# Attention rows stored as turned quarters: VectorE instead of TensorE prepares the output projection's input

## What was changed

Attention chunks are stored in another layout, `attn_quarters`: for each tile of 128 tokens a 128x128 square whose row is (quarter of channels, token within its group of 32) and whose column is (group of 32 tokens, channel within its quarter). A store now takes eight DMAs of 32 partitions with pieces of 128 bytes. A square loaded as it is and passed through one VectorE transpose of 32x32 blocks is the turned attention tile, so TensorE's 32 transposes and ScalarE's 32 copies of them are gone; `turn_attention` on VectorE takes their place. `attn_cur` has four buffers instead of two. In the drain it follows the items "HT"; in step n of the shared loop it comes behind the norm chain of front n+4. "HX" of tile 2 moves to the end of the list, behind the last "RC".

GpSimd's second reading of x starts at the output copy of the fourth attention chunk (`s_oe`). The third group of tiles is chosen in steps 24 and 25 instead of 25 and 26, its ranks and slots come in step 25 instead of 27, and in a step with both the choice stands ahead of the slots. In steps 28 and 29 the parts 0 and 1 of the choice stand ahead of `turn`. At the end of the shared and of the routed loop the last `move` is halved: ScalarE takes 8 blocks, VectorE (`last_move`) the other 8, and TensorE waits for both.

```diff
-          25: ((2, 0),), 26: ((2, 1), (2, 2))}
+          24: ((2, 0), (2, 1)), 25: ((2, 2),)}
 CHOOSE_FIRST = {28: 3, 29: 4}
-COUNT_AT = {12: 0, 20: 1, 27: 2, 28: 3, 29: 4}
+COUNT_AT = {12: 0, 20: 1, 25: 2, 28: 3, 29: 4}
...
-             ("HX", 0, 4), ("HX", 1, 3), ("HF", 3, 2), ("HX", 2, 1)]
+             ("HX", 0, 4), ("HX", 1, 3), ("HF", 3, 2)]
+    plan.append(("HX", 2))
...
-        attn_rows = dram("attn_rows", [T, C])
+        attn_quarters = dram("attn_quarters", [NT, P, P])
...
+        N_ST = QP * G * HD // QW
...
+        NAC = 4
+        attn_cur = sb("attn_cur", [P, NAC, C])
...
+        attn_store = attn_quarters.rearrange("t (i a) (g b) -> g a t i b", i=QP, g=QP)
...
-            def load_attn(n, k):
-
-                if k >= 2:
-                    wait_apart(sp, s_to, n - 1)
-                sp.dma_start(attn_cur[:, k % 2, :], rows(attn_rows, n)).then_inc(s_ac[k % 2], 16)
+            def load_attn(n):
+
+                if n >= NAC:
+                    sp.wait_ge(s_toe, n - NAC + 1)
+                sp.dma_start(attn_cur[:, n % NAC, :], attn_quarters[n]).then_inc(s_ac[n % NAC], 16)
...
-                    sp.dma_start(attn_tiles[:, t0:t0 + CT, w0:w0 + G * HD],
-                                 n_sb[n % 2].rearrange("p t j d -> p t (j d)")).then_inc(s_ast[n % 2], 16)
+                    i0, i1 = w0 // QW, (w0 + G * HD) // QW
+                    for g in range(QP):
+                        for i in range(i0, i1):
+                            sp.dma_start(attn_store[g][:, t0:t0 + CT, i, :],
+                                         n_sb[n % 2].rearrange("p t j d -> p t (j d)")[g * QW:(g + 1) * QW, :, (i - i0) * QW:(i - i0 + 1) * QW]
+                                         ).then_inc(s_ast[n % 2], 16)
...
-                            sp.wait_ge(s_ast[i], 16 * NG * QC // 2)
-                        load_attn(0, 0)
-                        load_attn(1, 1)
+                            sp.wait_ge(s_ast[i], 16 * N_ST * NG * QC // 2)
+                        for k in range(NAC):
+                            load_attn(k)
 
                 if item[0] == "HT" and item[1] >= 1:
-                    load_attn(item[1] + 1, item[1] + 1)
+                    load_attn(item[1] + NAC - 1)
...
-                if k < NT - LEAD - 2:
-                    load_attn(n + LEAD + 2, k + LEAD + 2)
+                if n < NT - LEAD - NAC:
+                    load_attn(n + LEAD + NAC)
...
-            pool.wait_ge(s_vout, NCH)
+            pool.wait_ge(s_oe, QC)
...
-                if item[0] == "HT":
-                    k = item[1]
-                    act.wait_ge(s_to, k + 1)
-                    if k >= 2:
-                        act.wait_ge(s_op, k - 1)
-                    nc.scalar.copy(attn_t[:, k % 2, :], psum[:, k % NA, HP:]).then_inc(s_toe, 1)
...
+                def move(n, k, last=False):
...
-                    for dst, src in quarter_blocks(k):
+                    for dst, src in quarter_blocks(k, range(QP // 2) if last else range(QP)):
...
-                move(count - 1, count - 1)
+                move(count - 1, count - 1, True)
...
-                if item[0] == "HT":
+                if item[0] == "HF":
                     k = item[1]
                     if k == 0:
                         pe.wait_ge(s_ar, n_a)
                     if k >= NA:
                         pe.wait_ge(s_x1, k - NA + 1)
-                    pe.wait_ge(s_ac[k % 2], 16 * (k // 2 + 1))
-                    nc.tensor.transpose(psum[:, k % NA, HP:], attn_cur[:, k % 2, :], ident).then_inc(s_to, 1)
...
-                    nc.tensor.transpose(psum[:, 0, HP:], attn_cur[:, k % 2, :], ident).then_inc(s_to, 1)
...
-                    if shared and k < count - LEAD - 1:
-                        turn(n + LEAD + 1, k + LEAD + 1)
...
+                pe.wait_ge(ss["last_half"], 1)
...
-                pe.wait_ge(s_toe, turns)
...
+            def turn_attention(n):
+
+                dve.wait_ge(s_ac[n % NAC], 16 * (n // NAC + 1))
+                if n >= 2:
+                    dve.wait_ge(s_op, n - 1)
+                nc.vector.transpose(attn_t[:, n % 2, :], attn_cur[:, n % NAC, :]).then_inc(s_toe, 1)
...
+                if item[0] == "HT":
+                    turn_attention(item[1])
...
+                def last_move(n, k):
+                    dve.wait_ge(ss["at"], n + 1)
+                    dve.wait_ge(ss["dn"], n - 1)
+                    for dst, src in quarter_blocks(k, range(QP // 2, QP)):
+                        i = nc.vector.tensor_copy(dst, src)
+                    i.then_inc(ss["last_half"], 1)
...
+                    if isinstance(n, int) and n == count - 1:
+                        last_move(n, k)
...
+                    if n < count - LEAD - 1:
+                        turn_attention(n + LEAD + 1)
                     first = CHOOSE_FIRST.get(n)
                     if first is not None:
+                        for part in range(2):
+                            choose(first, part)
                         if n + LEAD - 1 < count:
                             turn(n + LEAD - 1, n + LEAD - 1)
-                        for part in range(3):
-                            choose(first, part)
+                        choose(first, 2)
...
+                    if n == count - 1:
+                        last_move(n, n)
                     if first is None and n + LEAD - 1 < count:
                         turn(n + LEAD - 1, n + LEAD - 1)
+                    for g, part in CHOOSE.get(n, ()):
+                        choose(g, part)
                     if first is None and n in COUNT_AT:
                         slots(COUNT_AT[n])
-                    for g, part in CHOOSE.get(n, ()):
-                        choose(g, part)
```

More of the change, by code:

```diff
@@ L401, in pipe @@
         def pipe(tag):
-            names = ("xg_ready", "xt", "xte", "up", "silu", "a", "at", "ate", "dn", "ye", "rows_0", "rows_1",
+            names = ("xg_ready", "xt", "xte", "up", "silu", "a", "at", "ate", "last_half", "dn", "ye", "rows_0", "rows_1",
                      "stored_0", "stored_1")
@@ L407, in program @@
         s_xr = [sem(f"x_row_loaded_{i}") for i in range(XR)]
-        s_ac = [sem(f"attention_tile_loaded_{i}") for i in range(2)]
-        s_to, s_toe = sem("attention_tile_transposed"), sem("attention_tile_t_ready")
+        s_ac = [sem(f"attention_tile_loaded_{i}") for i in range(NAC)]
+        s_toe = sem("attention_tile_t_ready")
         s_op, s_x1 = sem("out_projected"), sem("x1_ready")
@@ L437, in program, with quarter_blocks @@
         used_x = lambda n: 16 * (n // XR)
-        def quarter_blocks(k):
-            for g in range(QP):
+        def quarter_blocks(k, groups=range(QP)):
+            for g in groups:
                 for q in range(QP):
@@ L588, in _ @@
             for i in range(2):
-                sp.wait_ge(s_ast[i], 16 * NS // 2)
+                sp.wait_ge(s_ast[i], 16 * N_ST * NS // 2)
             def load_row(n, k):
@@ L851, in experts @@
             def experts(ss, count, u):
-                def move(n, k):
+                def move(n, k, last=False):
                     act.wait_ge(ss["at"], n + 1)
@@ L872, in step @@
                         move(n - 1, k - 1)
-                    if ss is sh and k < count - LEAD - 1:
-                        to_copy(n + LEAD + 1, k + LEAD + 1)
                     act.wait_ge(ss["up"], n + 1)
@@ L1132, in last_logits, with ranks @@
                 i.then_inc(s_gate, 1)
-            def ranks(g, turns):
+            def ranks(g):
                 t0, m = GROUPS[g]
                 pe.wait_ge(s_sel, g + 1)
-                pe.wait_ge(s_toe, turns)
                 if g >= 1:
```

21 lines of the change are left out of this document (3 added, 18 removed).

## The program it belongs to

```python
x = x + attention(layernorm(x))     # 8 heads of 16, causal, scores from gelu'd, rotated q and k;
                                    # v = ckv @ CV_w.T + b; out = attn(128 wide) @ OUT_w.T + b
xt = layernorm(x)
scores = sigmoid(xt @ gate_w.T)                 # 8 experts
top_scores, top_idx = top_k(scores, 2)          # normed to sum 2.5
y = silu(xt @ w1[e]) * (xt @ w3[e]) @ w2[e]     # e = each of the two, hidden width 352
shared = silu(xt @ sw1) * (xt @ sw3) @ sw2      # every token
x = x + sum_e weight_e * y_e + shared
```

## Where the time went without the edit

| | |
|---|---|
| median of 3 runs | 1467.7 us (1464.25 to 1468.35) |
| profiled execution, its own time | 1466.8 us |
| its span, first to last instruction | 1465.0 us |
| TensorE busy | 1378.9 us (94%) |
| VectorE busy | 929.1 us (63%) |
| ScalarE busy | 887.8 us (61%) |
| GpSimd busy | 513.0 us (35%) |
| up projections, L1086 | 1648 matmuls, 509.4 us |
| down projections, L1097 | 618 matmuls, 289.8 us |
| puts, L691 | 64, mean 977 ns; GpSimd idle before them 592.5 us |
| attention tiles loaded, L501 | 32, 64 KB each, 2.6 us to landing |
| attention chunks stored, L564 | 16, 128 KB each, 1.9 us to landing |

### One profiled run, no edit

The page is one execution under the profiler, slowest core; times in us unless marked ns, Lnnn a source line. Parts: engine busy times, 40 slices in busy tenths (PEclk is TensorE's granted clock), DMA queues, the critical chain, the costliest instruction groups (busy, mean ns, idle before and its releaser), DMA issues.

```text
span 1465.0 us, 22961 instructions
## 1 busy us (share of the span) xinstructions
PE 1378.9 (94%) x5773; PEld 674.3 (46%) x5774; DVE 929.1 (63%) x2696; ACT 887.8 (61%) x2584; POOL 513.0 (35%) x479
## 2 busy tenths in 40 slices
PE   6997799999999999889999989799999999999995
PEld 4553223333333333345555554455555555555552
DVE  4898889888888875577888884344444444444431
ACT  4663356666666777655665655366666666666663
POOL 0002445000000000000021336777777777777761
PEclk9997899999999999999999998899999999999997
DMA  7676754040050010156666642344444444444432
GB/s 218 224 221 205 252 182 159 5 120 6 5 127 5 5 48 5 44 165 193 194 204 184 212 152 63 79 76 77 76 76 76 77 76 77 76 76 77 76 73 29
DMA packets 129466, 157.29 MB, mean 107 GB/s; under 512 B 37558, under 2 KB 86966, under 8 KB 129118
## 3 DMA queue, kind: packets, MB, share of 16 engines
q1 hardware_dynamic: 101350, 100.23, 23.1%
q0 software_dynamic: 26128, 54.62, 17.3%
q10 hardware_dynamic: 1904, 1.46, 0.3%
HBM read 99.09 MB, written 59.11 MB: 108 GB/s over the span
## 4 chain that ended last, share of the span: by engine, by line
PE 79%; DVE 11%; issue 3%; DMA 2%; POOL 2%; ACT 2%; SPq 1%; ACTq 0%; DVEq 0%; POOLq 0%
PE psum L1086 31%; PE psum L1097 17%; PE psum L1007 9%; PE psum L989 7%; PE psum L971 7%; PE psum L921 4%; DVE arena L1285 3%; DVE psum L1283 2%; POOL table L691 2%; PE psum L1070 1%; PE psum L992 1%; DVE stats L1167 1%; ACT arena L757 1%; PE psum L914 1%; PE psum L1031 1%
## 5 line engine op out<-in xcount | busy, mean ns | idle before, releaser
L858 ACT COPY act_t<-act_q 32x96 f32<-32x96 f32 x1648 | 431.7, 262 | 144.3 <-DVE act_q L1378 126.2
L1086 PE MATMUL psum<-arena,xg_t 128*128 (+2 forms) x1648 | 509.4, 462 | 7.8 <-DVE xg_t L1256 7.8
L829 ACT ACTIVATE arena<-psum 128x512 f32<-128x512 f32 (+3 forms) x640 | 303.3, 536 | 182.9 <-PE psum L992 94.0
L1086 PEld LDWEIGHTS psum<-arena,xg_t 128*128 128x128 f32 x1648 | 312.6, 191 | 209.0 <-issue 55.5
L707 POOL DMA_INDIRECT xq<-xn_rows,quad_rows x284 | 271.4, 956 | 93.3 <-issue 86.3
L1097 PE MATMUL psum<-arena,act_t 128*128 (+3 forms) x618 | 289.8, 605 | 8.8 <-ACT act_t L858 8.7
L1285 DVE TENSOR_REDUCE arena<-psum 128x1 f32<-128x512 f32 x384 | 251.4, 684 | 42.4 <-PE psum L971 41.6
L691 POOL DMA_INDIRECT table<-const,slot_i x64 | 62.5, 977 | 592.5 <-DVE slot_i L1499 517.6
L971 PE MATMUL psum<-arena 96*128 96x512 bf16 (+3 forms) x640 | 219.6, 363 | 20.7 <-DVE arena L1283 9.9
L989 PE MATMUL psum<-arena 99*128 99x512 bf16 (+3 forms) x640 | 216.3, 355 | 4.2 <-DMA arena<-arena 3.7
L1368 DVE TENSOR_TENSOR act_sb<-psum,silu 128x352 f32<-128x352 f32 x103 | 53.9, 524 | 234.3 <-ACT silu L879 234.2
(11 more groups left out here) (145 smaller groups left out, 932.6 us busy)
## 6 DMA issues: line engine op xcount, KB each, us to landing
arena<-qk_parts SPq DMA_DIRECT2D x48, 256.0 KB, 6.3
arena<-in_w SPq DMA_DIRECT2D x16, 704.0 KB, 5.1
arena<-in_x SPq DMA_DIRECT2D x32, 256.0 KB, 4.3
arena<-in_x POOLq DMA_DIRECT2D x16, 512.0 KB, 3.8
xb_rows<-arena POOLq DMA_DIRECT2D x16, 512.0 KB, 3.2
xn_rows<-xg SPq DMA_DIRECT2D x32, 256.0 KB, 2.2
xq<-xn_rows SPq DMA_DIRECT2D x128, 64.0 KB, 2.1
out_rows<-y_sb SPq DMA_DIRECT2D x32, 256.0 KB, 2.3
```

What stands on the lines that cost most here:

```text
L829: nc.scalar.activation(probs[:, at_b % PS, d * P:], psum[:, NA + at_b % NBK, 0:CH - d * P], ACT.Exp, scale=float(HD) ** -0.5).then_inc(s_e, 1)
L858: i = nc.scalar.copy(dst, src)
L1086: i = nc.tensor.matmul(psum[:, bank + k % 2, 0:w], xg_t[:, k % LEAD if shared else k % 2, c, :], rhs, start=c == 0, stop=c == DC - 1)
```

## On the chip

The kernel now needs 1.0% less time.

| | kernel before | changed kernel |
|---|---|---|
| median of 5 runs | 1465.3 us (1461.7 to 1468.4) | 1454.05 us (1450.5 to 1454.1) |
| ratio of the two | | 0.9899, 95% interval 0.9878 to 0.9919 |
| profiled execution: span | 1465.0 us | 1452.2 us |

The account below looks back on a forecast made before the run. Bound: TensorE, except GpSimd's puts at the turn to routed blocks and waits in the drain, start and end. Terms -2.9 - 10.6 + 1.8 - 2.7 - 3.4 = -17.8 from 1466.8 gave 1449.0, stated as 1449.5; range 1443.5 to 1456.

Parts of the forecast that it names:

- Shared loop: Shared loop: 27 TensorE transposes removed at 0.11 us each, VectorE's added turn free in its idle time; -2.9 us.
- Third group: Turn to routed blocks: earlier slots let GpSimd's puts run without a gap, -11.4 us, less a 0.8 stall: -10.6.
- the predicted stands of 0.8 and 1.8 us: Shared loop after steps 24 and 25: TensorE waits for VectorE's late turns; the 1.8 us was taken as hidden.
- Tail: Last block: copies halved between ScalarE and VectorE end 2.2 us sooner, clock gives about 1.2 more; -3.4 us.
- the end the prediction gave as -4.2: Lower end of the last block's range, -2.1 to -4.2 us, where the scatter before it becomes the bound.
- Drain: Drain of attention: TensorE's two load waits, 3.4 us, go, but SyncE's eight stores a chunk delay VectorE; +1.8 us.
- part of it at the low clock: Drain: after standing since about 635.7, TensorE's tile 1 runs partly at the low clock, within the +1.8 us.
- near 641.9: Drain: time in us when TensorE starts tile 1, instead of 640.55 in the kernel before.
- Rival 2: Drain: small stores dominate, each costing SyncE 0.75 us, 5.1 us more, total 1454.5; chance 0.12.
- The doubled landing: Drain: if 128 B pieces doubled the stores' 2.5 us landing, about 2 us more, total 1451.
- the -3 that stood as the lower end: Drain: -3 us if the stores go out quicker than the chain needs them.
- The reload: GpSimd's later reload of x: TensorE's 3.67 us wait at 149.53 shrinks, -2.7 us (0 to -3.7); later cost nothing, worst +2.

Follow-up runs that it names:

- e4: Changed kernel with reload early, third group chosen late and last blocks moved by ScalarE alone; quarter stores and VectorE turns stay: 1468.6 us, ratio to before 1.0003.
- e5: Changed kernel with the third group again chosen in steps 25 to 27 and the order in steps 28 and 29 as before: 1465.2 us, ratio to before 0.9975.
- e9: The changed kernel run again, nothing altered: 1453.2 us, ratio to before 0.9890.
- e1: Changed kernel with GpSimd's reload of x begun early again, when the projections are done: 1458.4 us, ratio to before 0.9931.
- e2: Changed kernel with GpSimd's sixteen bias additions touching 16 columns instead of 1024, all transfers kept: 1448.0 us, ratio to before 0.9866.
- e7: Changed kernel with GpSimd's additions in pairs, both right behind a chunk's chain of short VectorE operations: 1447.5 us, ratio to before 0.9851.
- e10: e7 with four of the eight stores of each of the last two attention chunks issued by GpSimd (15th) and ScalarE (16th): 1441.9 us, ratio to before 0.9823.
- e3: Changed kernel with each pair of whole GpSimd additions waiting for a chunk's short VectorE operations on its maxima: 1452.8 us, ratio to before 0.9901.
- e11: Kernel before with only the edit of e7, paired additions behind VectorE's chains: 1457.7 us, ratio to before 0.9926.
- e8: Changed kernel with each GpSimd addition cut into eight pieces of 128 columns: 1462.8 us, ratio to before 0.9963.
- e6: Changed kernel with the last block's sixteen activation copies all on ScalarE in both loops: 1453.8 us, ratio to before 0.9902.

## Afterwards

### Why the prediction was right, and where it was not

**Shared loop: right.** Predicted: 8.23 us a tile, an extra turn of about 0.35 us in VectorE's idle time. The changed kernel:

```profile
L1238 DVE STREAM_TRANSPOSE attn_t<-attn_cur x24: 292/303/308, 656.1 to 848.8; 128x128 f32<-128x128 f32 x24
...
659.63 4.95 PE L1063 MATMUL psum<-arena,xg_t 128*128 128x360 f32 x16
...
667.85 4.95 PE L1063 MATMUL psum<-arena,xg_t 128*128 128x360 f32 x16
```

8.22 us a tile against 8.34, and 0.30 for the turn. e4 and e5 price the transposes at -2.3 us from the third up projection on; predicted were -2.9 for all of them. Reading a price off the distance of two starts (0.11), not off the transpose's own 0.27, was right.

**Third group: right.** Rows of GpSimd's puts, TensorE's stand and the first routed matmul in the changed kernel, to be set against the earlier trace rows:

```profile
855.34 0.97 POOL L698 DMA_INDIRECT table<-const,slot_i  x1 [6.68 <-PE psum L1063]
...
859.35 1.36 PE L1047 MATMUL psum<-out_wt,attn_t 128*128 128x512 f32 x2 [1.72 <-DVE attn_t L1238]
...
888.53 0.97 POOL L698 DMA_INDIRECT table<-const,slot_i  x1 [0.30 <-DVE slot_i L1497]
...
898.01 0.97 POOL L698 DMA_INDIRECT table<-const,slot_i  x1 [0.30 <-issue]
...
913.59 11.97 PE L1063 MATMUL psum<-arena,xg_t 128*128 x32 [5.53 <-DVE xg_t L1231]
```

34 puts from 855.34 to 898.01 without a gap, 1.29 us each; the predicted stands of 0.8 and 1.8 us are 0.7 (a tile of 8.93 us) and 1.72; the last group's slots arrived at 888.2, just as the queue reached them, between the forecast 885 and 890. It is worth 9.6 to 9.8 us by e5 against the changed kernel and e9; the term said 10.6. The stage itself varies where only other code differs (261.07 to 262.07 in e1, e2 and e7 to e10, 263.57 in e3), so one execution can't tell 9.6 from 10.6.

**Tail: right in mechanism, 0.8 to 1.0 us too large.** VectorE, ScalarE and TensorE at the end of the changed kernel:

```profile
1433.02 0.58 DVE L1362 STREAM_TRANSPOSE act_q<-act_sb 128x384 f32<-128x384 f32 x1
1433.63 1.77 DVE L1368 COPY act_t<-act_q 32x96 f32<-32x96 f32 x8
1435.43 0.75 DVE L1383 TENSOR_SCALAR y_sb<-psum,block_pair 128x512 f32<-128x512 f32 x1
...
1433.63 2.18 ACT L859 COPY act_t<-act_q 32x96 f32<-32x96 f32 x8 [1.20 <-DVE act_q L1362]
...
1436.34 4.53 PE L1074 MATMUL psum<-arena,act_t 128*128 x6 [1.84 <-DVE y_sb L1383]
```

The two halves end at 1435.4 and 1435.8, as worked out. But the down projection waits for y of the block before, which frees its bank and now stands behind VectorE's eight copies: the step "VectorE's eight (0.15 to 0.25 us each) take no longer" counted the copies and not what is queued behind them. In e3 that last down projection ran in 2.84 us instead of 4.53 and the tail was no shorter (25.11): the last scatter then waited 3.90 us for the one before. That was the end the prediction gave as -4.2, and it is reached at -2.7.

**Drain: the size was off, +4.1 for +1.8.** The chain was the one described, with SyncE's stores at its head. Its steps, as changes against the kernel before, predicted and then measured: 14th to 15th store -1.1 and -1.4; 15th to 16th -0.3 and +1.2; 16th store to the second up projection +2.8 and +2.9; from there to the third +0.45 and +1.45. So two terms of the sum were mis-sized. Between the last two stores SyncE's eight issues took 4.10 us (0.51 each) for the 3.4 taken, and the four loads of tile 2 took 2.51 for 1.74. And "part of it at the low clock" was put at 0.45 us: after a stand of 4.89 us the second up projection ran at a mean granted clock of 0.72, 6.82 us for 4.95. The prediction's "near 641.9" seems to fit the 641.31 seen, but it was counted from the kernel before's 14th store, and here that store came 1.9 us earlier: from it the second up projection is 1.3 us later than forecast. Rival 2 (small stores dominate, 5.1 us more) named the place; 2.3 us more came, and a store cost SyncE 0.45 to 0.55 us, not 0.75. The doubled landing that the prediction priced at 2 us did not come: the 128 small stores land 1.5 us (median) after their issue, where the 16 large ones took 1.9, and the last one, issued near 632.7, had VectorE running 1.9 us later. e10 takes most of the wait away and ends 2.3 us below the kernel before, near the -3 that stood as the lower end.

**The reload: two errors of opposite sign.** "-2.7 (0 to -3.7)" for the transfer at 149.53 was right as far as it went (3.4 came, see below):

```profile
146.08 0.59 PE L981 MATMUL psum<-arena 99*128 99x512 bf16 x1 [0.31 <-DMA arena<-arena]
```

But the start gained 9.5. Both kernels run the same VectorE instructions here, in the same order, so the distance between the same instruction in the two traces shows where. Three such pairs, before and changed: behind the wait at 149, behind the meeting at 160.70, and behind the slight one at 193.56.

```profile
150.47 0.43 DVE L1283 CUSTOM_DVE_ANT_0 psum<-psum,constb 128x256 f32<-128x256 f32 x1 [3.79 <-PE psum L971]
147.02 0.43 DVE L1265 CUSTOM_DVE_ANT_0 psum<-psum,constb 128x256 f32<-128x256 f32 x1 [0.43 <-PE psum L963]
...
174.44 0.42 DVE L1283 CUSTOM_DVE_ANT_0 psum<-psum,constb 128x256 f32<-128x256 f32 x1
166.72 0.42 DVE L1265 CUSTOM_DVE_ANT_0 psum<-psum,constb 128x256 f32<-128x256 f32 x1
...
202.34 0.69 DVE L1285 TENSOR_REDUCE arena<-psum 128x1 f32<-128x512 f32 x1 [1.73 <-PE psum L971]
192.80 0.69 DVE L1267 TENSOR_REDUCE arena<-psum 128x1 f32<-128x512 f32 x1 [0.62 <-PE psum L963]
```

The distance is 0.1 us until 142, then 3.45, 7.72 and 9.54. So the wait was 3.4 of the 9.5 us. The other 6.1 came at the meetings: 4.3 at the one 2.75 us too long, 1.8 at the one 0.48 too long. That is more than they last, and the clock falls at both: from 190 to 210 us it is 0.92 and 0.91 before and 1.00 in the changed kernel, and five us behind the first meeting, before and changed, it is 0.50 and 1.00 (columns as in e10's windows):

```profile
165.00:170.00 5.00, 5.00 (x23) 2.01 (x26) 4.71 (x14) 1.26 (x3) 2.66 (x2) 0.50 0.52 194
165.00:170.00 5.00, 4.78 (x39) 1.78 (x37) 5.00 (x14) 2.80 (x7) 0.00 (x0) 1.00 0.99 226
```

"It now runs from about 299 to 420 beside the load of the next unit, which has some 30 us to spare, and is needed at 527: nothing, at worst +2" is the step that failed. It asked only what the moved work does to DMA queues. It also runs beside VectorE's chains, and three meetings cost 6.2 us (306.58 against 300.4 in e2, e4 and e11). The remaining 1.4 (300.4 against 298.97 in before, e7 and e10) also occurs without any meeting, and all of it lies between the 5th and the 6th store (36.56 and 35.20 us): from 336 to 342 us the granted clock is 0.72 in e11 and 1.00 in e7. What lowers it there is open, and so whether the meetings cost 6.2 us or 7.6.

Gain and loss of the reload in sum: -1.9 us, where -2.7 stood. The total came within 5 us of the forecast because 6.8 us gained and 7.6 lost nearly cancel, not because that part was understood. What remains of the miss is 2.3 in the drain, 1.5 in the loop and 0.8 each in the tail and the reload, less 0.4 gained in the routed loop.

The list of what would show it: the tile distance, both stands, the gapless puts, 15.6 us from the last put to the routed matmul, and no stand at 149 came as said. Wrong were "all earlier by 3 to 4 us" of the puts (they began 0.2 later: at the third up projection the changed kernel is 2.2 us behind, and the tiles up to there win only this back), "The last down projection 2.2 us after VectorE's last transpose of it" (2.7), and "VectorE resuming about 4 us after the last is issued", which is not what the prediction's own chain gives (633.4 to 635.2): it was 1.5 us after the issue had ended. Of the rivals, none became the bound.

### What to carry to other kernels

When work moves to another place, ask of each engine's instructions, not only of its transfers, what they will lie beside: a GpSimd elementwise operation can hold up short VectorE operations that sit on the critical chain, and where they meet, place it right behind that chain (e7) rather than cut it up (e8). A stand of TensorE is priced with the clock that follows it: meetings of 2.6 to 2.8 us cost 1.2 to 1.7 times their length here, and two short ones (0.5 us in the kernel before, 1.4 in e1) some three to four times theirs. When a wait ends with the last of several DMAs, issue them from more than one queue (e10), and judge a change by the lengths of stages, since whole times of the same kernel spread by 1 us (e2) to 14 (e8).

### What the runs showed of the hardware

- A VectorE operation of 0.17 us on 128x16 in SBUF (multiplication, cast, multiply-subtract, subtraction) lasts up to 2.96 us (e1) beside a GpSimd addition of 2.37 us; reductions from PSUM (0.67 to 0.69 us) and the chain's own reduction in SBUF (0.17 to 0.21) don't. With the same addition in eight instructions it lasted up to 2.65 us, and got in only ahead of the last of the eight.
- GpSimd's additions keep their 2.33 to 2.39 us in every trace that has them whole: in these meetings only VectorE pays.
- A meeting of 2.6 to 2.8 us cost 3.2 to 3.5 us in the middle of attention (the changed kernel, e5, e6, e9: 51.6 to 51.9 us from the 4th to the 5th store against 48.4) and 4.3 to 4.6 near 160 us (before against the changed kernel, e1 against e4).
- A 128x128 float32 transpose by 32x32 blocks takes 0.30 us, against 0.69 for 512 columns.
- A store of 32 partitions in pieces of 128 bytes costs SyncE 0.45 to 0.55 us to issue (3.62 to 4.36 for eight in the changed kernel), ScalarE 0.45 (1.80/4), GpSimd 0.55 (2.21/4). It lands 1.5 us (median) after its issue.
- After a stand of 4.89 us an up projection ran at a mean granted clock of 0.72 and took 6.82 us; after one of 0.88 us, at 1.00, 4.95 (e10).
